# A bidirectional Mamba mixer: backward C rows ahead of the preparation round, the Silu block at state 11, and rounds dealt anew

## The diff under test

`OWN` goes from states 6, 9, 11, 15 to 2, 5, 9, 15. The C row of the backward product of an `OWN` state was issued on TensorE at the start of the next even chunk, behind the rounds of the odd chunk; it is now issued in the odd chunk itself, behind `turn_input` and `add_up` and ahead of those rounds. ScalarE's Silu block (two Silus of `xc`, one of `z`, with a table load before and after) moves from chunk 30 to the end of chunk 22 (`SHUT` = 11); the backward decay of state 12 is issued ahead of it, and two backward inputs behind it in chunk 25. The convolutions of the next pair move from chunks 23 to 29 to chunks 15 to 21, and the other rounds, their waits on `PR`, and the states for which GpSimd makes half of the backward input are dealt anew. The operations and their sizes are the same.

```diff
@@ -1478,7 +1478,7 @@
 BRING, CRING = 4, 3
 
 
-OWN = (6, 9, 11, 15)
+OWN = (2, 5, 9, 15)
 V_ORDER = [sd for s in range(DS) for sd in ([(s - 1, 1)] if s else []) + ([(s, 0)] if s in OWN else [])] + [(DS - 1, 1)]
 V_AT = {sd: k for k, sd in enumerate(V_ORDER)}
 G_AT = {s: k for k, s in enumerate(s for s in range(DS) if s not in OWN)}
@@ -1486,25 +1486,27 @@
 C_ROW = {**{(s, 1): s for s in range(DS)}, **{(s, 0): DS + k for k, s in enumerate(OWN)}}
 
 
-POOL_TILES = {3: 2, 4: 2, 6: 2, 7: 2, 9: 2}
+POOL_TILES = {2: 2, 3: 2, 8: 2, 12: 2, 13: 2}
 T_AT = {s: k for k, s in enumerate(POOL_TILES)}
 NT_POOL = len(T_AT)
 
 
+SHUT = 11
 EXP_TABLE = "natural_log_exp_and_others"
-PE_AT = {1: [("dt", 0, 0, k) for k in range(2)], 3: [("dt", 0, 1, k) for k in range(2)], 5: [("z", 0)], 7: [("z", 1)],
-         9: [("dt", 1, 0, k) for k in range(2)], 11: [("bc", d, k) for d in range(2) for k in range(2)], 12: [("bT", 0)],
-         13: [("dt", 1, 1, k) for k in range(2)], 22: [("uT", 0)], 26: [("uT", 1)]}
-PE_NEXT = {c: [("conv", d, k, tap) for tap in range(DC)] for c, d, k in ((23, 0, 0), (25, 0, 1), (27, 1, 0), (29, 1, 1))}
-ACT_AT = {2: [("pre_step", 0, 0)], 4: [("pre_step", 0, 1)], 5: [("exp_plus1", 0, 0)], 6: [("gate", 0)], 7: [("ln_off", 0, 0)], 8: [("gate", 1)],
-          9: [("exp_plus1", 0, 1)], 10: [("pre_step", 1, 0)], 11: [("ln_off", 0, 1)], 12: [("bc",)], 13: [("bT",)], 14: [("pre_step", 1, 1)],
-          15: [("exp_plus1", 1, 0)], 16: [("ln_off", 1, 0)], 18: [("exp_plus1", 1, 1)], 20: [("ln_off", 1, 1)], 22: [("part1",)], 23: [("uT", 0)],
-          25: [("part2",)], 27: [("uT", 1)]}
-ACT_NEXT = {24: [("conv", 0, 0)], 26: [("conv", 0, 1)], 28: [("conv", 1, 0)]}
-POOL_AT = {8: [("less_exp", 0, 0)], 9: [("less_off", 0, 0)], 10: [("step_size", 0, 0)], 11: [("times_x", 0, 0)], 12: [("less_exp", 0, 1)],
-           13: [("less_off", 0, 1)], 14: [("step_size", 0, 1)], 15: [("times_x", 0, 1)], 16: [("rest",)], 17: [("less_exp", 1, 0)], 18: [("less_off", 1, 0)],
-           19: [("step_size", 1, 0)], 20: [("times_x", 1, 0)], 21: [("less_exp", 1, 1)], 22: [("less_off", 1, 1)], 23: [("step_size", 1, 1), ("rest2",)],
-           24: [("times_x", 1, 1)]}
+PE_AT = {1: [("dt", 0, 1, k) for k in range(2)], 3: [("z", 0)], 5: [("z", 1)], 7: [("dt", 1, 0, k) for k in range(2)],
+         11: [("dt", 1, 1, k) for k in range(2)], 13: [("bc", d, k) for d in range(2) for k in range(2)], 14: [("bT", 0)],
+         26: [("uT", 0)], 27: [("uT", 1)]}
+PE_NEXT = {**{c: [("conv", d, k, tap) for tap in range(DC)] for c, d, k in ((15, 0, 0), (17, 0, 1), (19, 1, 0), (21, 1, 1))},
+           31: [("dt", 0, 0, k) for k in range(2)]}
+ACT_AT = {0: [("pre_step", 0, 0)], 1: [("exp_plus1", 0, 0)], 2: [("pre_step", 0, 1)], 3: [("ln_off", 0, 0)], 4: [("gate", 0)],
+          5: [("exp_plus1", 0, 1)], 6: [("gate", 1)], 7: [("ln_off", 0, 1)], 8: [("pre_step", 1, 0)], 11: [("exp_plus1", 1, 0)],
+          12: [("pre_step", 1, 1)], 13: [("ln_off", 1, 0)], 14: [("bc",)], 15: [("bT",)], 17: [("exp_plus1", 1, 1)], 19: [("ln_off", 1, 1)],
+          20: [("part1",)], 25: [("part2",)], 27: [("uT", 0)], 28: [("uT", 1)]}
+ACT_NEXT = {16: [("conv", 0, 0)], 18: [("conv", 0, 1)], 20: [("conv", 1, 0)], 22: [("conv", 1, 1)]}
+POOL_AT = {4: [("less_exp", 0, 0)], 5: [("less_off", 0, 0)], 6: [("step_size", 0, 0)], 7: [("times_x", 0, 0)], 8: [("less_exp", 0, 1)],
+           9: [("less_off", 0, 1)], 10: [("step_size", 0, 1)], 11: [("times_x", 0, 1)], 14: [("less_exp", 1, 0)], 15: [("less_off", 1, 0)],
+           16: [("step_size", 1, 0)], 17: [("rest",)], 18: [("times_x", 1, 0)], 20: [("less_exp", 1, 1)], 21: [("less_off", 1, 1)],
+           22: [("step_size", 1, 1), ("rest2",)], 23: [("times_x", 1, 1)]}
 
 
 def mixer_tables(core, on):
@@ -1965,43 +1967,45 @@
                     for c in range(CHUNKS):
                         s = c // 2
                         if c % 2 == 0:
+                            if s == SHUT and live(i, 1):
+                                back_decays(i - 1, (u + 1) % 2, s + 1)
                             if s + 1 < DS and live(i, 1):
                                 decays(i - 1, (u + 1) % 2, s + 1)
-                            if s + 1 == DS and live(i, -1):
-                                prep(i + 1, (u + 1) % 2, ("conv", 1, 1))
+                            if s + 1 == DS and live(i, 0):
+                                decays(i, u, 0)
+                        if c % 2 and s != SHUT:
+                            for ahead in (1, 2) if s == SHUT + 1 else (2,):
+                                if s + ahead < DS and live(i, 1):
+                                    back_input(i - 1, (u + 1) % 2, s + ahead)
+                                if s + ahead >= DS and live(i, 0):
+                                    back_input(i, u, s + ahead - DS)
+                            if s + 1 < DS and live(i, 1):
+                                back_decays(i - 1, (u + 1) % 2, s + 1)
                             if s + 1 == DS and live(i, 0):
                                 back_decays(i, u, 0)
-                                decays(i, u, 0)
-                        if c + 2 == CHUNKS:
+                        if live(i, 0):
+                            for what in ACT_AT.get(c, ()):
+                                prep(i, u, what)
+                        if c in (24, 26) and live(i, 2):
+                            turned_back(i - 2, (c - 24) // 2)
+                        if c == 30 and live(i, 2):
+                            j = i - 2
+                            act.wait_ge(S["out_ps"], j + 1)
+                            at(act, S["out_stored"], 16 * j)
+                            func(o[:].rearrange("p n d -> p (n d)"), PR[:], ACT.Copy).then_inc(S["out_read"], 1)
+                        if c == 10 and live(i, -1):
+                            turned(i + 1)
+                        if c in (21, 29) and live(i, -2):
+                            normed(i + 2, (c - 21) // 8)
+                        if live(i, -1):
+                            for what in ACT_NEXT.get(c, ()):
+                                prep(i + 1, (u + 1) % 2, what)
+                        if c == 2 * SHUT:
                             if live(i, -1):
                                 silu(i + 1, (u + 1) % 2)
                             if live(i, 0):
                                 silu_gate(i, u)
                                 nc.scalar.preload_act_table_set(EXP_TABLE)
-                        if c % 2:
-                            if s + 2 < DS and live(i, 1):
-                                back_input(i - 1, (u + 1) % 2, s + 2)
-                            if s + 2 >= DS and live(i, 0):
-                                back_input(i, u, s + 2 - DS)
-                            if s + 1 < DS and live(i, 1):
-                                back_decays(i - 1, (u + 1) % 2, s + 1)
-                        if live(i, 0):
-                            for what in ACT_AT.get(c, ()):
-                                prep(i, u, what)
-                        if c in (17, 19) and live(i, 2):
-                            turned_back(i - 2, (c - 17) // 2)
-                        if c == 20 and live(i, 2):
-                            j = i - 2
-                            act.wait_ge(S["out_ps"], j + 1)
-                            at(act, S["out_stored"], 16 * j)
-                            func(o[:].rearrange("p n d -> p (n d)"), PR[:], ACT.Copy).then_inc(S["out_read"], 1)
-                        if c == 21 and live(i, -1):
-                            turned(i + 1)
-                        if c in (26, 28) and live(i, -2):
-                            normed(i + 2, (c - 26) // 2)
-                        if live(i, -1):
-                            for what in ACT_NEXT.get(c, ()):
-                                prep(i + 1, (u + 1) % 2, what)
                 loop(act, 2, emit)
 
             @block.vector
...
@@ -2201,6 +2211,8 @@
                     for c in range(C2):
                         for k in range(DC):
                             prep(0, 0, ("conv", d, c, k))
+                for k in range(C2):
+                    prep(0, 0, ("dt", 0, 0, k))
 
                 def emit(i, u):
                     for c in range(CHUNKS):
@@ -2208,8 +2220,6 @@
                         j, par, p = (i - 1, (u + 1) % 2, s - 1) if s else (i - 2, u, DS - 1)
                         past = live(i, 1) if s else live(i, 2)
                         if c % 2 == 0:
-                            if past and p in OWN:
-                                c_rows(j, par, p, 1)
                             if past and s == 0:
                                 add_up(j, p, 0)
                             if live(i, 1):
@@ -2225,18 +2235,17 @@
                                 turn_input(i, 0)
                             if past and s:
                                 add_up(j, p, 0)
+                            if s in OWN and live(i, 1):
+                                c_rows(i - 1, (u + 1) % 2, s, 1)
```

(51 more changed lines are left out.)

## What the kernel has to compute

```python
def _mamba(x, in_w, conv_w, conv_b, xproj_w, dt_w, dt_b, A_log, D, out_w):
    xz = jnp.einsum('ble,ie->bli', x, in_w)
    xc, z = jnp.split(xz, 2, axis=-1)
    ...                                   # causal convolution of 4 taps
    xc = _silu(jnp.transpose(xt, (0, 2, 1)) + conv_b)
    x_dbl = jnp.einsum('bld,rd->blr', xc, xproj_w)
    dt, Bm, Cm = jnp.split(x_dbl, [DTR, DTR + DS], axis=-1)
    dt = jax.nn.softplus(jnp.einsum('blr,dr->bld', dt, dt_w) + dt_b)
    A = -jnp.exp(A_log)
    dA = jnp.exp(dt[..., None] * A)
    dBx = dt[..., None] * Bm[:, :, None, :] * xc[..., None]
    def step(h, inp):
        dA_t, dBx_t, C_t = inp
        h = dA_t * h + dBx_t
        y = jnp.einsum('bds,bs->bd', h, C_t)
        return (h, y)
    ...
    y = jnp.transpose(ys, (1, 0, 2)) + xc * D
    y = y * _silu(z)
    return jnp.einsum('bld,ed->ble', y, out_w)
...
out_f = _mamba(out, in_proj_w, conv_w_f, ...)
out_b = _mamba(out[:, ::-1], in_proj_w, conv_w_b, ...)[:, ::-1]
out = _layernorm(out_f + out_b, ln_g, ln_b)
```

## Baseline

| what | value |
|---|---|
| time, median of 3 | 3898.93 us (3891.07 to 3908.34) |
| profiled execution, its own time | 3890.92 us |
| its span | 3889.1 us |
| VectorE busy over the span | 2717.7 us (70%) |
| TensorE busy over the span | 2884.8 us (74%) |
| ScalarE busy over the span | 2222.7 us (57%) |
| GpSimd busy over the span | 2008.2 us (52%) |
| product by the gate in the mixer (L2051), once a pair | 16 times, first start 1772.6 us, last 3404.0 us |
| busy from 2000 to 2200 us, in the mixer | VectorE 173.95, GpSimd 172.46, ScalarE 166.01, TensorE 162.36 us |

### One profiled run, no edit

How to read it: one execution, slowest core, us unless ns; L and a number is a source line. 1 busy time by engine, 2 the same in 40 slices (tenths; PEclk the granted TensorE clock), 3 DMA queues, 4 the chain that set the end, 5 groups by cost and what they waited for, 6 DMA issues and landing times. The chain is left out here.

```text
span 3889.1 us, 60051 instructions
## 1 busy us (share of the span) xinstructions
PE 2884.8 (74%) x18634; PEld 2052.1 (53%) x18635; DVE 2717.7 (70%) x4018; ACT 2222.7 (57%) x3974; POOL 2008.2 (52%) x1364
## 2 busy tenths in 40 slices
PE   3999999521999950678888788888887887659934
PEld 2455555321666630256555555555555555559933
DVE  3788887443444447188888888888888889957743
ACT  1566665420333320388888888888888888622232
POOL 1011111265222212388888788888888889602234
PEclk9999999655999985799999999999999999979955
DMA  3444444411111144012222222222222222120050
GB/s 94 87 87 86 86 91 83 120 55 43 40 39 39 39 114 103 26 61 74 69 73 72 70 65 74 72 69 69 72 72 72 68 68 78 57 82 25 19 151 14
DMA packets 220446, 270.13 MB, mean 69 GB/s; under 512 B 36940, under 2 KB 139878, under 8 KB 215322
## 3 DMA queue, kind: packets, MB, share of 16 engines
q1 hardware_dynamic: 199874, 247.61, 24.2%
q0 software_dynamic: 12256, 18.82, 1.4%
q10 hardware_dynamic: 8064, 0.55, 0.2%
HBM read 219.79 MB, written 54.22 MB: 70 GB/s over the span
## 5 line engine op out<-in xcount | busy, mean ns | idle before, releaser
L1738 POOL TENSOR_TENSOR resid_x<-s_ux,s_B_rows 128x1024 f32<-128x1024 f32 x256 | 604.9, 2363 | 216.3 <-PE s_y L2096 216.3
L2016 DVE TENSOR_TENSOR_SCAN resid_x<-s_dA,resid_x 128x1024 f32<-128x1024 f32 x256 | 581.1, 2270 | 144.2 <-ACT s_dA L1829 144.2
L2024 DVE TENSOR_TENSOR_SCAN resid_x<-s_back_decay,s_back_in 128x1024 f32<-128x1024 f32 x256 | 583.4, 2279 | 35.5 <-ACT s_back_decay L1839 35.5
L2096 PE MATMUL s_y<-identity,resid_x 128*128 128x128 f32 x4096 | 548.9, 278 | 1.8 <-POOL resid_x L1746 1.1
L2096 PEld LDWEIGHTS s_y<-identity,resid_x 128*128 128x128 f32 x4096 | 487.7, 144 | 45.5 <-issue 19.2
L2031 DVE TENSOR_TENSOR resid_x<-resid_x,s_C 128x1024 f32<-128x1024 f32 x320 | 384.6, 1202 | 128.3 <-PE s_C L2073 127.0
L1746 POOL TENSOR_TENSOR resid_x<-resid_x,s_C_rows 128x1024 f32<-128x1024 f32 x192 | 454.5, 2367 | 35.4 <-DVE resid_x L2016 35.3
L1829 ACT ACTIVATE s_dA<-s_dt,s_A 128x510 f32<-128x510 f32 x512 | 330.2, 676 | 146.9 <-DVE resid_x L2016 138.5
L467 DVE TENSOR_REDUCE a_row_max<-a_maxscores 128x2 f32<-128x512 f32 x512 | 336.0, 682 | 81.1 <-PE a_maxscores L545 80.5
L2083 PE MATMUL s_back_in<-identity,resid_x 128*128 128x128 f32 x2048 | 295.6, 291 | 118.7 <-DVE resid_x L2024 83.2
L1850 ACT ACTIVATE resid_x<-s_uT,s_bT 128x256 f32<-128x256 f32 x864 | 370.2, 496 | 0.2
(11 more groups left out here) (333 smaller groups left out, 5535.1 us busy)
## 6 DMA issues: line engine op xcount, KB each, us to landing
s_B_rows<-forward_rows SPq DMA_DIRECT2D x256, 256.0 KB, 3.3
s_C_rows<-forward_rows SPq DMA_DIRECT2D x192, 256.0 KB, 3.4
a_Q<-split_qk SPq DMA_DIRECT2D x96, 192.0 KB
split_qk<-a_parts SPq DMA_DIRECT2D x32, 384.0 KB, 2.8
e_x<-slot_inputs SPq DMA_DIRECT2D x135, 65.0 KB
a_K<-split_qk SPq DMA_DIRECT2D x64, 128.0 KB
f_mod_rows<-mod_rows SPq DMA_DIRECT2D x16, 512.0 KB, 10.0
c_y<-choice_outputs SPq DMA_DIRECT2D x16, 512.0 KB, 6.8
```

Source lines behind the costliest of these rows:

```text
L1738: tt(R[s, 0], ux[par][:], brow[s % BRING][:].unsqueeze(1).broadcast_to([P, C2, W]), ALU.mult).then_inc(S["in_ready"], 1)
L2016: nc.vector.tensor_tensor_scan(r, a, r, 0.0, ALU.mult, ALU.add).then_inc(S["scanned"], 1)
L2024: nc.vector.tensor_tensor_scan(r[:, ::-1], a[:, ::-1], b[:, ::-1], 0.0, ALU.mult, ALU.add).then_inc(S["scanned"], 1)
L2096: last = mm(YP[:, t, c2 * P:(c2 + 1) * P], R[s, d][:, c2, t * P:(t + 1) * P], core.ident[:], is_transpose=True, start=((s, d) == (0, 1) an ...
```

## A guess before measuring

VectorE was taken to set the mixer's pace, waiting 14.6 us a pair for C rows and ScalarE. Gains of 6.8 and 1.8 less 2.5 us gave 6.1 us a pair, 98 us over 16: 3,805 us, range 3,765 to 3,870.

## On the chip

Faster: a run takes 2.8% less time than it did.

The kernel after takes 3787.94 us (median; 3783.44 to 3794.02), against 3897.91 us before: the ratio is 0.9717, 95% interval 0.969 to 0.9743, so 2.8% faster. The profiled execution took 3786.26 us, its span is 3784.4 us.

What follows compares the result with a forecast made beforehand.

Steps and rivals of the forecast that it cites:

- The C rows: In the mixer, issuing backward C rows ahead of TensorE's rounds cuts VectorE's waits by 6.8 us a pair, at all four states.
- The Silu block: On ScalarE, moving it from state 15 to 11 leaves 4.5 of 6.3 us of waits a pair; 1.8 go.
- The new waits of the dealt rounds: In states 7 to 11, convolutions, bc and exponentials in a row give ScalarE little slack: 2.5 us a pair of new waits.
- a forward C row behind such a round: On TensorE, rounds of 3.7 us now stand ahead of a forward C row: 1.5 us a pair left as waits.
- The sum: Over a mixer pair, 6.8 + 1.8 - 2.5 = 6.1 us gained; 16 pairs give 98 us.
- The strongest way to the other side: ScalarE late at state 11, block adds 5.55 us, two scans delayed: about 3,930 us; chance 0.06 of slower by over 0.5%.

## Afterwards

### Why the prediction came close, and where it was wrong

**The main cause is that VectorE no longer waits for C rows.** That wait fell from 8.3 to 0.6 us a pair (114.5 and 9.3 us in a window of 1,500 us), 7.7 us, while the time of a pair fell by 7.0 us, from 108.8 to 101.7, and the kernel's from 3897.91 to 3787.94 us. Work and its busy times are as they were. With the C rows of the four `OWN` states alone put back behind the rounds, the kernel after takes 3858.6 us and VectorE waits 75.6 us for C rows in the window, so this one edit takes back 71 us. The forecast was 3,805 us, from a gain of 6.1 us a pair; 3787.94 lies inside its range.

**The C rows: right in direction and nearly in size, incomplete in cause.** The forecast put the wait on TensorE's order (the C row issued behind a preparation round) and took 6.8 us a pair off for it; 7.7 went. It said that this holds for all four `OWN` states. It held for three: the waits behind states 6, 9 and 11 were 2.94, 1.94 and 2.67 us, 7.55 us a pair, and the backward product of state 15, with no round ahead of its C row, did not wait. And the order does not do this alone. With only the order changed, the kernel took 3850.61 us, a gain of 51 us, and still waited 3.6 us a pair for C rows; with only the rounds dealt anew (which preparation step stands in which chunk) it took 3858.6 us, a gain of 43 us, with 5.3 us of such waits. Together they gain 113 us against the same 3901.48 us of before, some 20 more than the sum. The forecast missed GpSimd, and behind it the clock. In the old deal TensorE's sum ahead of the C row of state 9 waits about 2.65 us for GpSimd's product as soon as VectorE runs faster. At the full clock VectorE's product then waits 1.93 us; where the granted clock falls to 0.51 behind that wait, it waits 3.02. Moving the C row ahead of that sum too gives 3842.27 us only: the wait turns into one for decays. In the kernel after, which spreads `OWN` and GpSimd's rounds otherwise, TensorE's waits for GpSimd ahead of its sums are 1.9 us in the window, against 56.4 us with the order alone; which of the moves relieved GpSimd, no run isolated. TensorE issues its matmuls in the order of the program, so one that waits holds the C row behind it. The Trainium skill, "TensorE: Matmul & The Clock Gate", section "Step-by-step: what each phase is for", says so: only weight loads are pulled ahead, the matmuls stay in program order. The trace agrees, with the C row held behind that wait.

**The Silu block: the wrong step.** The forecast laid all 6.3 us of ScalarE waits a pair to the block at state 15 and expected 4.5 us of them to remain after its move, a gain of 1.8. With the block left out of the loop the kernel before takes 3877.06 us: 24 us less than the 3901.48 us measured with it, so the block cost 1.5 us a pair there. With it left out of the kernel after, 3736.62 us: it costs 51 us there, 3.2 us a pair. The block is dearer by 27 us in the kernel after, with its new place and the new deal together; no run moved it alone. What did cost at the end of a pair was mostly the read of the last convolution, for which ScalarE waited 2.78 us ahead of the decays of state 0. With the decays alone put ahead of that read the kernel before takes 3869.44 us, 35 us less than the 3904.77 us measured with it. That swap lets the block start 2.4 us earlier too, so the 35 and the 24 us overlap. In the kernel after the waits at the end of a pair are gone and the convolutions no longer stand in states 12 to 15, so the forecast had the gain there for the wrong reason; no run moved the convolutions alone. Why the block is dearer at state 11 is read from the traces and was not isolated. At the end of a pair VectorE has one more instruction, the product by the gate of 1.2 us, ahead of the scan that needs the late decay; there the block left one wait of 1.70 us, and at state 13 it leaves 2.36 us. The other 0.79 us are for the backward decay, which has six backward inputs (2.49 us) and a turned-back copy (0.58 us) ahead of it, as the forecast had said. The block itself is 5.56 us long, two table loads of 1.28 us in it. The Trainium skill, "ScalarE: Activation LUTs", section "What ACT_TABLE_LOAD costs", gives about 1283 ns for the load, as the trace has, and about 1380 ns of drain with it; here the Silu's first instruction starts 1.29 us after the load's start, and no such gap is seen; for this kernel the measurement counts.

**The new waits of the dealt rounds: right, a little small.** 2.5 us a pair were forecast for states 7 to 11; the backward scans of states 8 and 9 wait 1.23 and 1.89 us for their decays, 3.1 us, since ScalarE waits 2.23 us for the bc round and 2.67 us for a convolution ahead of those decays. For a forward C row behind such a round 1.5 us a pair were left in the sum; the one that waits, behind a convolution, costs 0.71 us.

**The sum.** Waits for ScalarE were forecast at 6.3 - 1.8 + 2.5 = 7.0 us a pair and are 5.6 (82.5 us over 14.75 pairs); waits without a releaser, not in the sum, are 0.9 (13.2 us). C waits were forecast at 1.5 and are 0.6. Behind the block 3.15 us are left for the 4.5 forecast, and the dealt rounds make 3.1 for 2.5. So the closeness of 3,805 to 3787.94 us is in part luck: errors of both signs, and one gain laid to the wrong cause, nearly cancelled.

**The strongest way to the other side did not come.** It had ScalarE reach state 11 late and the block add its full 5.55 us and two delayed scans, about 3,930 us. ScalarE reached it in time, with a wait of 0.40 us for TensorE just ahead of the block. The waits behind the block are 2.36 and 0.79 us, since VectorE's work on state 12, whose decays stand ahead of the block, covers the rest.

### What to carry to other kernels

When four engines are each over 80% busy and each issues in a fixed order, look at what stands ahead of a short instruction that the pacing engine needs, and put that instruction first; here 0.38 us of work waited behind rounds of 2 to 3.7 us. Then look again: once the pacing engine runs faster, the next one that is nearly full (GpSimd here) sets the same instruction back; here the order gave 51 us in the old deal and 71 us in the new one. The price of a long block is measured by leaving it out, not by adding up the waits around it: a neighbour that stands in the same place, as the convolution here, is paid from the same waits.

### What the runs showed of the hardware

TensorE's granted clock fell after idle stretches. While ScalarE ran the Silu block in the kernel after, TensorE had nothing from 2668.5 to 2673 us; then its transposes took twice as long, 1.96 us for eight where 1.04 is usual (windows: start and end, length, busy us of TensorE, its weight loads, VectorE, ScalarE and GpSimd with counts, granted clock, DMA share, GB/s):

```profile
2660.00:2668.50 8.50, 8.34 (x51) 5.82 (x49) 8.50 (x6) 8.08 (x12) 8.50 (x7) 1.00 0.20 65
2668.50:2673.00 4.50, 0.00 (x0) 0.00 (x0) 2.14 (x2) 4.47 (x8) 4.50 (x3) 0.89 0.03 8
2673.00:2678.00 5.00, 4.93 (x22) 4.68 (x23) 4.21 (x4) 4.85 (x10) 4.54 (x3) 0.50 0.48 152
2678.00:2690.00 12.00, 11.04 (x91) 10.15 (x90) 12.00 (x8) 11.89 (x26) 10.55 (x5) 0.97 0.28 90
```

The granted clock is 0.50 from 2673 to 2678 us, the lower of its two levels, 1.2 GHz, and back near full behind it. The first backward input behind the gap took about 0.9 us more for it, and VectorE's waits there name ScalarE's decays, so no wait of VectorE is put down to the clock here. In the kernel with only the order changed it did cost. TensorE had waited 2.66 us for GpSimd there, the granted clock was 0.51 for the next 5.9 us, and the C row came about 1.1 us later than in a pair with the same wait and the full clock (3.02 us of VectorE's waiting against 1.93). The fall did not come at the same place in every pair: the sum right behind the wait was slow from start to end in five pairs of fourteen, and in the pair with the full-clock sum only the output projection behind it was, 3.47 us.

In the kernel after, TensorE pauses without a releaser at the start of every second pair from 2178 to 2801 us, four times. The loop's body holds two pairs, and the first and last pairs are written out beside it, so the turn of the loop is the likely place. Its timeline at one of them:

```profile
2589.09 1.09 PE L2100 MATMUL s_y<-identity,resid_x 128*128 128x128 f32 x8 [1.69 <-issue]
...
2592.95 0.76 PE L2100 MATMUL s_y<-identity,resid_x 128*128 128x128 f32 x5 [2.13 <-issue]
```

VectorE then waits 0.76, 1.22 and 1.56 us, and the waits at these four places are all of the 13.2 us in the window for which no releaser is named. The kernel before has such a pause too, 1.83 us ahead of an instruction at 2208.16 us; there VectorE's waits name ScalarE's forward decays, 1.98 and 2.91 us in that pair where others have 1.60 and 1.70. So part of it was paid before the change too, under another name. What makes the pause, no run shows.
